# Depthwise stage of a convolution block: halved input and band loads, weights turned beside the last two chunks, one block for both stages

## The diff under test

It has these parts. Each load of x of a group, and of the filters' band, is two DMAs of half a row per partition; the statistics wait for the first half, then the second. The first x load goes ahead of the filters' loads, and the second x load waits for the first to land. Strips 1 and 3 of group 0 are normalised on ACT. The statistics of groups 2 and 3 move from ahead of step 0 into steps 0 and 1, and `group_mean` and `group_var` move from behind convolutions 5 and 6 to behind 6 and 7. The batch-norm vectors are loaded as rows and turned by one matmul. The load of w3 moves from ahead of step 0 to step 1, and the scaling of weights from steps 1 to 3 and 28 to 29 to steps 4 to 24. The three taps of the weight transform go to ACT in steps 28 and 29, its rest on DVE to steps 29 and 30. Six weight groups are turned in step 30 and six in step 31. The first half image is loaded in step 30, normalised on POOL, and the first part of its transform is in step 31. `wt` moves to `mid`, `wk` to `low`. Both stages are in one block, with no boundary between.

```diff
 def load_x(n, q):
-    sp.dma_start(Xa[q], x3[:, bass.ds(n * CC, CC), :]).then_inc(xa_loaded[q], 16)
+    for h in range(2):
+        sp.dma_start(Xa[q][:, h * NT:(h + 1) * NT], x3[:, bass.ds(n * CC, CC), h * NT:(h + 1) * NT]
+                     ).then_inc(xa_loaded[q][h], 16)
 def load_band(n, s):
-    v = vec_d[bass.ds(n * (CC // 2), CC // 2)]
-    src = bass.AP(v.tensor, v.offset, [[1, BLOCK], [1, CC * 2 * BAND]])
-    sp.dma_start(S[s][0:BLOCK].rearrange("p c k z m -> p (c k z m)"), src).then_inc(s_loaded[s], 16)
+    half = CC * BAND
+    for h in range(2):
+        v = vec_d[bass.ds(n * (CC // 2) + h * (CC // 4), CC // 4)]
+        src = bass.AP(v.tensor, v.offset, [[1, BLOCK], [1, half]])
+        dst = S[s][0:BLOCK].rearrange("p c k z m -> p (c k z m)")[:, h * half:(h + 1) * half]
+        sp.dma_start(dst, src).then_inc(s_loaded[s], 16)
...
+load_x(0, 0)
 sp.dma_start(dwa, dw7.rearrange("(p k) o y x -> p k (o y x)", k=2)).then_inc(s_dw, 16)
 sp.dma_start(dwb, dwk.rearrange("(p k) o y x -> p k (o y x)", k=2)).then_inc(s_dw, 16)
-load_x(0, 0)
...
+for h in range(2):
+    sp.wait_ge(xa_loaded[0][h], 16)
 load_x(1, 1)
...
 # PE, in step n behind convolution c
-if has(n, CHUNKS - 4):
-    if c == 5:
+if 0 < n < CHUNKS - 3:
+    if c == CC - 2:
         group_mean(n + 3)
-    if c == 6:
+    if c == CC - 1:
         group_var(n + 3)
+for g in weights_behind(n, c):
+    weights_group(g)
...
+def weights_behind(n, c):
+    if n == CHUNKS - 2:
+        return ((), (0,), (), (1,), (), (2,), (3,), (4, 5))[c]
+    if n == CHUNKS - 1 and c < KW:
+        return (KW + c,)
+    return ()
...
 # ACT, ahead of the blocks of group 0
+for k in ACT_STRIPS:
+    dst, src = strip(0, 0, k)
+    nc.scalar.activation(dst, src, ACT.Identity, bias=st[0][:, 0:1], scale=st[0][:, 1:2]).then_inc(xp_first, 1)
...
 # DVE
 for k in range(BLOCKS):
-    if k == 1:
-        stat_deviation(1, 0, 1)
     take_low(0, 0, k)
-    stat_piece(0, 2, k)
-stat_piece(0, 2, PIECES - 1)
-bn_variance()
...
+if is_step(n, CHUNKS - 1) and c % 2 == 1 and c < 5:
+    prepare(dve, c // 2, 0)
...
 # POOL
-pool.wait_ge(w_full, W_GROUPS)
+pool.wait_ge(w_full, KW)
...
+pool.wait_ge(mem.first_loaded[0], 32)
+for c in range(CT):
+    nc.gpsimd.tensor_scalar(mem.xn[c][:, 1:X_ROWS + 1, 1:W + 1], mem.X[0][:, c], mem.stp[0][:, c, 1:2],
+                            mem.stp[0][:, c, 0:1], ALU.mult, ALU.add).then_inc(mem.xn_ready[c], 1)
```

More of the change, by code:

```diff
@@ L128, in build, with _ @@
         consts = (ident_d, perm_d, gmat_d)
-        depthwise(nc, sb, sem, bank, pair, mem, weights, consts, dw7, dwk, x3, vec_d, sc_d, dw_d, st_d)
-        dense(nc, sb, sem, bank, mem, x3, dw_d, st_d, out3)
+        first = depthwise(nc, root, sb, sem, bank, pair, mem, weights, consts, dw7, dwk, x3, vec_d, sc_d, dw_d, st_d)
+        second = dense(nc, root, sb, sem, bank, mem, x3, dw_d, st_d, out3)
+        block = root.enter_context(nc.Block())
+        @block.gpsimd
+        def _(pool):
+            first.pool(pool)
+        @block.sync
+        def _(sp):
+            first.sync(sp)
+            second.sync(sp)
+        @block.tensor
+        def _(pe):
+            first.tensor(pe)
+            second.tensor(pe)
+        @block.scalar
+        def _(act):
+            first.scalar(act)
+            second.scalar(act)
+        @block.vector
+        def _(dve):
+            first.vector(dve, second.prepare)
+            second.vector(dve)
     return nc
 class Memory:
+    pass
+class Stage:
     pass
@@ L160, in wait, with depthwise @@
         eng.wait_ge(sem, value)
[L163 removed]
+def depthwise(nc, ctx, sb, sem, bank, pair, mem, weights, consts, dw7, dwk, x3, vec_d, sc_d, dw_d, st_d):
     T, A, GS = pair, [bank[0], bank[1], bank[6]], bank[7]
@@ new lines, in depthwise @@
+    stage = Stage()
+    gmat = sb(ctx, "gmat", [P, P])
+    perm = sb(ctx, "perm", [P, P])
+    Xa = [view(mem.low, q * HW, [HW])[0] for q in range(X_SLOTS)]
+    at, Xp = 0, []
+    for s in range(2):
+        t, at = view(mem.mid, at, [STRIPS * STRIP_SIZE])
+        Xp.append(t)
+    ws, at = view(mem.mid, at, [3, C])
+    wk = [view(mem.low, co * WK_SIZE, [KW, 3, C])[0] for co in range(CT)]
+    wt = mem.wt
+    at, Oc, D, S = 0, [], [], []
+    for s in range(2):
+        t, at = view(mem.high, at, [CC, CELL])
+        Oc.append(t)
@@ new lines, in depthwise @@
+    for s in range(2):
+        t, at = view(mem.high, at, [2, CC, BLOCKS, P], F16)
+        D.append(t)
+    for s in range(2):
+        t, at = view(mem.high, at, [CC // 2, 2, 2, BAND], F16)
+        S.append(t)
+    wn, at = view(mem.high, at, [CT, C, 9])
+    wc, at = view(mem.high, at, [CT, C])
+    dwa, at = view(mem.high, 0, [2, K7 * K7])
+    dwb, at = view(mem.high, at, [2, K7 * K7])
+    vec, at = view(mem.high, at, [2, BAND])
+    vech, _ = view(mem.high, at, [2, 2, BAND], F16)
+    dmax, dmin, dinv, dscale = (sb(ctx, n, [P, 2]) for n in ("dmax", "dmin", "dinv", "dscale"))
@@ new lines, in depthwise @@
+    sc = [sb(ctx, f"sc{s}", [P, CC]) for s in range(2)]
+    tail = sb(ctx, "tail", [1, P], F16)
+    pn = sb(ctx, "pn", [P, 3, 4, CT])
+    bn_rows = sb(ctx, "bn_rows", [3 * 4 * CT, P])
+    sd, rs, rt, fold = (sb(ctx, n, [P, 3, CT]) for n in ("sd", "rs", "rt", "fold"))
+    wmax, wmin, winv = (sb(ctx, n, [P, CT]) for n in ("wmax", "wmin", "winv"))
+    wfac = sb(ctx, "wfac", [P, 3, CT])
+    bn = [sb(ctx, f"bn{s}", [P, PIECES, 6]) for s in range(2)]
+    mv = sb(ctx, "mv", [P, 2])
+    dev = sb(ctx, "dev", [P, 2])
@@ new lines, in depthwise @@
+    var, std = (sb(ctx, n, [P, 1]) for n in ("var", "std"))
+    newton = sb(ctx, "newton", [P, 3])
+    neg = [sb(ctx, f"neg{s}", [P, 1]) for s in range(2)]
+    st = [sb(ctx, f"st{s}", [P, 2]) for s in range(2)]
+    s_const, s_zero = sem("constants_loaded"), sem("padding_zeroed")
+    s_dw, s_filter, s_vec = sem("dw_loaded"), sem("filter_steps"), sem("vectors_stored")
+    w_loaded, bn_loaded, bn_turned = sem("w_loaded"), sem("bn_loaded"), sem("bn_turned")
+    ident_loaded = sem("ident_loaded")
@@ new lines, in depthwise @@
+    w_step, bn_sqrt, w_taps = sem("weight_steps"), sem("bn_sqrt"), sem("weight_taps")
+    w_full, w_high, w_low = sem("weights_full"), sem("weights_high"), sem("weights_low")
+    xa_loaded = [[sem(f"xa_loaded{q}_{h}") for h in range(2)] for q in range(X_SLOTS)]
+    xp_ready, xp_first = sem("xp_ready"), sem("first_strips_by_act")
+    t_full, t_high, t_low = sem("t_full"), sem("t_high"), sem("t_low")
+    sc_loaded = [sem(f"scale_loaded{s}") for s in range(2)]
+    s_loaded = [sem(f"s_loaded{s}") for s in range(2)]
@@ new lines, in depthwise, with run @@
+    cv_full, cv_free = sem("cv_full"), sem("cv_free")
+    o_stored = mem.o_stored
+    st_stored = [sem(f"st_stored{s}") for s in range(2)]
+    q_pieces, q_aggr, q_gmean = sem("bn_pieces"), sem("bn_aggr"), sem("group_mean")
+    q_diff, q_dev, q_gvar = sem("mean_diff"), sem("deviation"), sem("group_var")
+    q_var, q_newton = sem("group_var_scaled"), sem("rsqrt_steps")
+    q_std, q_rstd, q_shift = sem("group_std"), sem("group_rstd"), sem("group_shift")
+    def run(eng, step):
+        for n in range(CHUNKS):
+            step(n, n // 2, n % 2, n // 4, n % 4)
@@ new lines, in depthwise, with weights_scaled, weights_ready, pair_of @@
+    W_GROUPS = CT * KW
+    BN_STEPS = 13
+    SCALE_STEPS, TURN_STEPS = 11, 8
+    FILTER_STEPS = 13
+    def weights_scaled():
+        return BN_STEPS + SCALE_STEPS * CT
+    def weights_ready(co):
+        return weights_scaled() + TURN_STEPS * (co + 1)
+    MIXED = [("block", 0), ("block", 1), ("weights", 0), ("block", 2), ("block", 3), ("weights", 1), ("block", 4),
+             ("block", 5)] + [("weights", g) for g in range(2, W_GROUPS)]
+    def pair_of(kind, i):
+        return T[MIXED.index((kind, i)) % 2]
@@ new lines, in block_pair, with wait_pair, gpsimd, normalise @@
+    def block_pair(n, v):
+        return pair_of("block", v) if n == CHUNKS - 1 else T[v % 2]
+    def wait_pair(pe, kind, i):
+        at = MIXED.index((kind, i)) - 2
+        if at < 0:
+            pe.wait_ge(t_low, (CHUNKS - 1) * BLOCKS + at + 1)
+            return
+        before, j = MIXED[at]
+        if before == "block":
+            pe.wait_ge(t_low, (CHUNKS - 1) * BLOCKS + j + 1)
+        else:
+            pe.wait_ge(w_low, j + 1)
+    def gpsimd(pool):
+        def normalise(n, s, q):
+            pool.wait_ge(q_rstd, n + 1)
+            wait(pool, t_full, (n - 1) * BLOCKS)
+            pool.wait_ge(s_zero, 8)
+            nc.gpsimd.tensor_tensor(st[s][:, 0:1], neg[s][:], st[s][:, 1:2], ALU.mult).then_inc(q_shift, 1)
+            first = isinstance(n, int) and n == 0
+            for k in POOL_STRIPS if first else range(STRIPS):
+                dst, src = strip(s, q, k)
+                nc.gpsimd.tensor_scalar(dst, src, neg[s][:], st[s][:, 1:2], ALU.add, ALU.mult
+                                        ).then_inc(xp_ready, STRIPS // len(POOL_STRIPS) if first else 1)
+        for s in range(2):
```

(180 more changed lines are left out.)

1438 lines of the change are left out of this document (644 added, 794 removed).

## The computation

```python
def _bn(x, g, b, m, v):
    scale = g / jnp.sqrt(v + EPS)
    return x * scale[None, :, None, None] + (b - m * scale)[None, :, None, None]

def _silu(x):
    return x * jax.nn.sigmoid(x)

def block(x, w3, g1, b1, m1, v1, w1, g2, b2, m2, v2, dw7, dwk, g3, b3, m3, v3):
    rep = _silu(_bn(_conv(x, w3, 1), g1, b1, m1, v1) + _bn(_conv(x, w1, 0), g2, b2, m2, v2))
    y = rep + _conv(x, dw7, 3, groups=DIM) + _conv(x, dwk, K // 2, groups=DIM)   # K = 7
    return _silu(_bn(y, g3, b3, m3, v3))

x = x + block(_gn(x), ...)      # _gn: group norm, 32 groups of 8 channels
```

## The kernel as it stood

| what | value |
|---|---|
| median of the runs | 1772.47 us |
| profiled execution, its own time | 1773.14 us |
| its span | 1771.4 us |
| PE busy | 1656.7 us (94%) |
| DVE busy | 1550.5 us (88%) |
| ACT busy | 877.9 us (50%) |
| POOL busy | 170.3 us (10%) |
| DMA | 345.07 MB, mean 195 GB/s |
| chain that ended last | PE 66%, DVE 1%, issue 1% |

### Profiler output for the unedited kernel

How to read it: one execution, slowest core, us unless ns; L and a number is a source line. 1 busy time by engine, 2 the same in 40 slices (tenths; PEclk the granted TensorE clock), 3 DMA queues, 4 the chain that set the end, 5 groups by cost and what they waited for, 6 DMA issues and landing times.

```text
span 1771.4 us, 31643 instructions
## 1 busy us (share of the span) xinstructions
PE 1656.7 (94%) x13256; PEld 1142.4 (64%) x13256; DVE 1550.5 (88%) x2447; ACT 877.9 (50%) x943; POOL 170.3 (10%) x176
## 2 busy tenths in 40 slices
PE   3889999999995799999999999999999999999998
PEld 2779999999984455555555555555555555555554
DVE  5788888888878999999999999999999999999994
ACT  1456666666663544444444444444444444444432
POOL 2233333333320000000000000000000000000000
PEclk9999999999998899999999999999999999999999
DMA  8999999999964255454554545545454444545433
GB/s 182 246 239 247 276 272 278 282 281 281 252 173 148 111 178 209 154 196 147 186 200 163 186 147 197 190 166 184 147 203 183 174 175 152 207 175 182 167 123 132
DMA packets 126161, 345.07 MB, mean 195 GB/s; under 512 B 26818, under 2 KB 93122, under 8 KB 121666
## 3 DMA queue, kind: packets, MB, share of 16 engines
q1 hardware_dynamic: 126018, 343.04, 60.8%
HBM read 239.97 MB, written 103.04 MB: 194 GB/s over the span
## 4 chain that ended last, share of the span: by engine, by line
PE 66%; DVE 1%; issue 1%; ACT 0%; DVEq 0%
PE pair L980 33%; PE bank L980 33%; DVE high L1110 0%; DVE high L1206 0%; DVE mid L1082 0%; DVE high L1101 0%; DVE mid L1094 0%; ACT high L1061 0%; ACT high L1056 0%; DVE mid L1099 0%; DVE high L1103 0%; DVE high L1089 0%; DVE high L1102 0%; DVE high L1202 0%; DVE mid L1098 0%
## 5 line engine op out<-in xcount | busy, mean ns | idle before, releaser
L980 PE MATMUL bank<-high,low 128*128 128x392 f16 x3456 | 593.3, 331 | 19.0 <-DVE high L1110 15.0
L980 PE MATMUL pair<-high,low 128*128 128x392 f16 x3456 | 591.2, 331 | 5.2 <-issue 4.5
L980 PEld LDWEIGHTS bank<-high,low 128*128 128x128 f16 x3456 | 335.6, 97 | 268.8 <-issue 27.0
L980 PEld LDWEIGHTS pair<-high,low 128*128 128x128 f16 x3456 | 335.0, 97 | 253.8 <-issue 11.4
L433 PE MATMUL bank<-high 120*128 120x168 f16 (+3 forms) x4608 | 308.0, 222 | 4.3 <-DMA high<-band_vectors 3.7
L433 PEld LDWEIGHTS bank<-high 120*128 120x128 f16 (+1 forms) x4608 | 304.1, 99 | 7.1 <-DMA high<-band_vectors 3.8
L1021 ACT ACTIVATE high<-high,bias,scale 128x1568 f32<-128x1568 f32 x63 | 106.8, 1695 | 387.9 <-DVE high L1149 387.9
L615 DVE TENSOR_TENSOR high<-pair,high 120x1024 f16<-120x1024 f32 x192 | 234.1, 1220 | 38.4 <-ACT high L507 38.2
L507 ACT CAST high<-pair 120x1024 f16<-120x1024 f32 x192 | 194.2, 1011 | 147.5 <-PE pair L411 147.5
L411 PE MATMUL pair<-perm,mid 128*120 128x128 f32 (+1 forms) x1536 | 213.7, 284 | 16.4 <-DVE high L615 11.9
L1006 ACT CAST high<-high 128x1218 f16<-128x1218 f32 x128 | 154.5, 1207 | 85.8 <-DVE high L1103 53.7
(11 more groups left out here) (105 smaller groups left out, 1086.2 us busy)
## 6 DMA issues: line engine op xcount, KB each, us to landing
low<-in_x SPq DMA_DIRECT2D x32, 1568.0 KB, 20.5
depthwise_out<-high SPq DMA_DIRECT2D x32, 1568.0 KB, 14.1
high<-depthwise_out SPq DMA_DIRECT2D x64, 784.0 KB, 7.4
high<-in_x SPq DMA_DIRECT2D x64, 784.0 KB, 8.7
out<-high SPq DMA_DIRECT2D x63, 784.0 KB, 4.3
high<-band_vectors SPq DMA_DIRECT2D x32, 900.0 KB, 10.4
low<-in_x SPq DMA_DIRECT2D x16, 1624.0 KB, 7.8
mid<-in_x SPq DMA_DIRECT2D x16, 1624.0 KB, 7.8
```

The lines of the kernel that those rows point to most:

```text
L980: last = nc.tensor.matmul(acc, wt[:, ci, k, dx, zw, c * P:(c + 1) * P], U[h][:, zx, ci, k, :, dx:dx + W], start=(n == 0), stop=(n == 9 * C ...
```

## Timing with the edit

Faster: a run takes 1.7% less time than it did.

The change makes the kernel 1743.54 us (median of 4 runs, 1743.17 to 1745.11) where the kernel before took 1772.51 us beside it. The ratio is 0.9833, with an interval of 0.9822 to 0.9845: 29 us faster where 62 us were forecast, and outside the forecast range of 1693 to 1729 us.

The account below looks back on a forecast made before the run. The prediction took PE to bound both stages, with the dense stage's 1187 us unchanged. Its gains, 24 + 14 + 7 + 17 = 62 us, gave 1710 us, with a range of 1693 to 1729 us.

Parts of the forecast that it names:

- The seam's term: From step 31 to the dense start: about 20 us expected, 30 less, with 6 more in step 30; 24 us net gain.
- The steady term: PE's 0.76 us wait for the aggregate ahead of `group_mean` in 28 steps goes: 21 us at most, 14 counted.
- The head and the first steps: Before the first convolution: net 7 us less; slow first steps, w3 and scaling spread: 17 of 24 us gained.
- The way to the other side: Full DMA queue, halved loads cost more per byte: steps stretch 15% to 17.3 us, giving 1780 us; chance of slower 0.03.

## Afterwards

### Why the prediction was wrong

**What made the kernel faster.** Both kernels convolve 32 groups of channels in steps 0 to 31 and then run the dense stage, which took 1187 us in both. So the 29 us are how much earlier its first matmul starts, and they have two causes. The largest is the seam between the stages: from the start of step 28 to the first dense matmul it took 97.9 us before and 78.7 us after, 19.2 us less, and DVE's busy time there fell by nearly the same, from 82.0 to 62.5 us. Giving DVE only its six tap products and two normalisings back cost 10.5 us of the kernel's time (1754.05 us against 1743.54) and 9.4 us of the seam, with the order of the work kept. Putting the weight groups and the first transform of the image back to the end cost only 3.3 us. So the main cause of the shorter seam is DVE's work moved to ACT and POOL, and not that the weights are turned earlier. The remaining 6 us or so were not tested: DVE has the weights' scaling no longer in the seam, and it begins the rest of the weights' transform in step 29 instead of step 31. The second cause is the place of the two small statistics matmuls in each step: moved back alone, from behind convolutions 6 and 7 to behind 5 and 6, they made the kernel 1761.34 us, 17.8 us more, and a plain step 15.07 us instead of 14.13. Over steps 6 to 27 that is a gain of 20.7 us, of which 8.7 were left, for the reason given below.

**The seam's term, 24 us.** The prediction had 30 us less from step 31 to the dense stage and 6 us more in step 30. Measured: 31.4 less (50.1 to 18.7 us), but 12.2 more in steps 28 to 30. Step 30, where the transform and six weight groups load DVE too, grew by 7.9 us, from 17.7 to 25.6 us. Steps 28 and 29 grew by 4.3 us, for which the prediction put nothing. Net 19.2; the mechanism was right, the price of moving work forward was put at half of what it was.

**The steady term, 14 us.** The prediction took the 0.76 us wait ahead of the first statistics matmul in each of 28 steps, 21 us at most, and cut it to 14 for fear of the full DMA queue. The queue was the wrong reason: plain steps shrank by 0.94 us, which is 20.7 us over the 22 steps 6 to 27. But these steps together gained 8.7 us, so 12 us were lost again. Most of that is the weights' scaling, which the change spreads over them and which lengthens steps 9, 13, 17, 21 and 25 by 1.4 to 4.4 us. With the scaling cut to 2 of 256 input channels the kernel took 1731.28 us, 12.3 us less: 9.4 us of it in steps 6 to 27 and 1.4 us in step 5. Step 17 stayed long without it. The prediction saw the scaling leave the early steps and did not charge for where it went. That the net came as near to 14 us as it did is in part luck.

**The head and the first steps, 7 + 17 us: the step that failed.** The prediction held that the first convolution would come 7 us earlier, and that 17 of the 24 us which the steps lost on their steady pace would go once the load of w3 and the scaling were spread. Step 0 started 3.3 us earlier (2.4 us by its first matmul, 40.45 us instead of 42.82), and steps 0 to 5 took 112.2 us instead of 110.6: together 1.6 us instead of 24. That is 22 of the missing 33 us. Not all of the 24 us lay in the first steps, either: steps 0 to 5 were 20 us above six plain steps, and step 30 had 2.7. Four things show:

- In the head the wait of 5.8 us for group 1's deviation went, as the prediction had it. But PE then waited 5.2 us for group 1's aggregate, because DVE waited 3.0 and 1.7 us for the halves of group 1's x. In the program that load stands behind the filters' preparation and now also behind the landing of the first x; it was issued at 15.42 us instead of 7.57. The prediction charged the queueing of the filters for DVE's first statistics alone, which began at 14.1 us instead of 12.2, and did not see that the second x would come later too.
- Steps 2 and 3 did gain, as forecast: they took 30.0 us together instead of 36.9.
- The statistics of groups 2 and 3, taken out of the head, came into steps 0 and 1, which took 26.1 and 20.5 us instead of 20.1 and 21.4. PE waited there for these statistics and for the strips on POOL behind them, and the granted clock was 0.86 and 0.77. With the old order of these statistics alone they took 19.7 and 14.1 us at a clock of 1.00, and the kernel 1736.35 us, 7.2 us less. The prediction counted what the head lost and not the work that the steps gained.
- The eleven small batch-norm operations stand at the start of step 4, in front of an evacuation for which PE waits 4.3 us; the step takes 20.2 us instead of 17.1. In the kernel before they ran in step 1, which had lost 3.7 us to a late band load. What they cost was not isolated, but with the scaling cut away step 4 was 20.2 us all the same.

**The way to the other side.** The prediction's danger, a full DMA queue that halved loads make worse, was not there. With full-size loads the kernel took 1750.02 us, 6.5 us more.

What it is worth by itself that two strips of group 0 are normalised on ACT, that the batch-norm vectors come as rows, and that both stages are one block, no run shows.

### What to carry to other kernels

When work is moved out of a visible stall, price it where it lands: in a loop that alternates an engine's short evacuations with PE's matmuls, little work put at the wrong place lengthens the step although the engine is idle for over 10% of the loop. Here a reduction of 2.54 us on DVE, ahead of an evacuation, made steps of 14.1 us into 16.9 and 18.6 us. For a seam, compare the busy time of the engine that ends last in it before and after; here the seam shrank by 19.2 us for 19.5 us of DVE work less. A table of step starts, one line for each step from a recurring DMA issue, finds such losses. A list of waits alone does not show them whole: of the 12.8 us that steps 0 and 1 lost by the moved statistics, only 7 were waits, and the rest was PE's busy time at a lower granted clock.

### What the runs showed of the hardware that was not expected

A DMA share of 1.0 was no sign of a limit. From 160 to 300 us the share was 1.01 at 273 GB/s before, 1.01 at 283 GB/s after, and 1.02 at 294 GB/s with the scaling cut away: the same share, 8% more bytes per second.

Tiny DVE operations can take a microsecond beside POOL. In step 4 of the kernel after (timeline):

```profile
120.58 0.17 DVE L792 TENSOR_TENSOR rt<-rs 128x6 f32<-128x6 f32 x1
120.70 4.96 POOL L349 TENSOR_SCALAR mid<-low,neg,st 128x952 f32<-128x952 f32 x4
...
121.00 0.92 DVE L794 TENSOR_SCALAR rt<-rt 128x6 f32<-128x6 f32 x1
...
122.18 1.03 DVE L797 TENSOR_TENSOR fold<-rs,pn 128x6 f32<-128x6 f32 x1
...
123.47 1.02 DVE L799 TENSOR_TENSOR pn<-pn 128x6 f32<-128x6 f32 x1
124.53 0.19 DVE L800 TENSOR_TENSOR bias<-pn 128x2 f32<-128x2 f32 x1
124.64 1.04 DVE L801 COPY bias<-pn 128x2 f32<-128x2 f32 x1
...
126.91 1.19 PE L509 MATMUL pair<-perm,mid 128*120 128x128 f32 x8 [4.27 <-DVE high L738]
```

Four operations on 2 or 6 values per partition take 0.92 to 1.04 us while POOL normalises, others of the same kind 0.17 to 0.20. The four end at 121.92, 123.21, 124.49 and 125.68 us, each 0.02 us after one of POOL's four strips (121.90, 123.19, 124.47 and 125.66). In the kernel before, three of these operations are long, with 1.04 to 1.12 us, and end within 0.03 us of the ends of strips as well; the product into `fold`, 1.03 us in the kernel after, ran there behind the last strip and took 0.17 us. So each long one looks like a short operation that waited for the strip to end. One that starts inside a strip and is short all the same, at 120.78 us, does not fit, and no run varied it. The Trainium skill, "GPSIMD Engine Reference", section "Specifications", says that POOL shares its SBUF interfaces with VectorE and that DVE instructions with two SBUF inputs, or in a mode that uses two ports, contend with it. The trace agrees in so far as all the long ones lie beside POOL's strips.
